# Token shift of a layer norm by DMA, its two steps on ScalarE, and another order of the attention slots

**Profile.** One profiled execution on the slowest core, in us unless ns is written; L12 is line 12 of the kernel. 1 busy time (PEld: TensorE's weight loads), 2 busy tenths in 40 slices (PEclk: granted clock), 3 DMA queues, 4 the chain that ended last, 5 costly groups with the idle time before them and its releaser, 6 DMA issues.

```text
span 1890.4 us, 85184 instructions
## 1 busy us (share of the span) xinstructions
PE 1728.1 (91%) x33584; PEld 1372.1 (73%) x33584; DVE 1614.8 (85%) x3868; ACT 1389.9 (74%) x3701; POOL 1331.2 (70%) x1226
## 2 busy tenths in 40 slices
PE   5888789999999998899998899998999998899997
PEld 3555468877777887777877678786787877778776
DVE  6887789999589998699996799996799995899985
ACT  4788668777578876687885788786678776777865
POOL 3444578888388887488885688884788883888872
PEclk9999889999999999999999999999999999999999
DMA  5000021111121111211111211110211110211111
GB/s 132 6 6 4 4 74 36 45 34 36 27 77 35 34 45 25 68 39 43 34 34 36 69 36 36 43 34 24 81 36 34 42 38 24 70 46 34 34 36 49
DMA packets 59088, 77.47 MB, mean 41 GB/s; under 512 B 16608, under 2 KB 31674, under 8 KB 57914
## 3 DMA queue, kind: packets, MB, share of 16 engines
q1 hardware_dynamic: 58938, 75.36, 15.2%
HBM read 22.63 MB, written 1.05 MB: 13 GB/s over the span
## 4 chain that ended last, share of the span: by engine, by line
PE 59%; DVE 13%; POOL 10%; issue 8%; ACT 8%; SPq 1%; DMA 0%; POOLq 0%; DVEq 0%; ACTq 0%
PE y_ps L524 9%; PE s_ps L476 8%; PE proj_ps L455 7%; PE tr_ps L465 6%; POOL qk L1520 5%; PE pv_ps L506 5%; PE proj_ps L457 4%; PE proj_ps L456 4%; ACT square L819 4%; DVE by_cos L1092 3%; PE s_ps L699 3%; DVE by_sin L1092 3%; DVE sumsq L1104 3%; PE y_ps L516 2%; POOL p_sb L1537 2%
## 5 line engine op out<-in xcount | busy, mean ns | idle before, releaser
L1513 POOL TENSOR_TENSOR qk<-by_cos,by_sin 128x512 f32<-128x512 f32 x388 | 498.4, 1285 | 199.3 <-DVE by_sin L1092 198.3
L1520 POOL TENSOR_TENSOR qk<-qk,inv_norm 128x512 f32<-128x512 f32 x388 | 404.3, 1043 | 83.0 <-ACT inv_norm L825 68.4
L819 ACT ACTIVATE square<-proj_ps 128x512 f32<-128x512 f32 x364 | 217.7, 598 | 109.7 <-PE proj_ps L457 92.6
L455 PE MATMUL proj_ps<-w_hi,x_hi 128*128 128x512 f32 x546 | 268.4, 492 | 22.8 <-DVE by_sin L1092 20.1
L1092 DVE TENSOR_TENSOR by_cos<-proj_ps,tab 128x512 f32<-128x512 f32 x364 | 249.7, 686 | 34.9 <-ACT square L819 32.9
L465 PE MATMUL tr_ps<-ident,qk 128*128 128x128 f32 x1544 | 238.7, 277 | 40.4 <-POOL qk L1520 25.8
L1104 DVE TENSOR_REDUCE sumsq<-square 128x8 f32<-128x512 f32 x388 | 262.1, 675 | 0.0
L465 PEld LDWEIGHTS tr_ps<-ident,qk 128*128 128x128 f32 x1544 | 181.0, 142 | 110.7 <-POOL qk L1520 79.2
L1092 DVE TENSOR_TENSOR by_sin<-proj_ps,tab 128x512 f32<-128x512 f32 x364 | 247.5, 680 | 0.0
L1526 POOL TENSOR_TENSOR s_sb<-s_sb,row_max 128x512 f32<-128x512 f32 x192 | 205.1, 1068 | 32.0 <-DVE row_max L1123 31.1
L457 PE MATMUL proj_ps<-w_hi,x_lo 128*128 128x512 f32 x546 | 217.5, 398 | 0.0
(11 more groups left out here) (173 smaller groups left out, 4101.0 us busy)
## 6 DMA issues: line engine op xcount, KB each, us to landing
arena<-v SPq DMA_DIRECT2D x388, 130.0 KB, 2.4
w_raw<-in_L_ffn_Wqkv SPq DMA_DIRECT2D x7, 1536.0 KB, 6.8
wo<-in_L_ffn_Wo SPq DMA_DIRECT2D x7, 512.0 KB, 4.0
w_raw<-in_L_ffn_W SPq DMA_DIRECT2D x7, 341.0 KB, 6.2
c_in<-in_ctx SPq DMA_DIRECT2D x16, 64.0 KB, 1.8
xn<-in_fside_BxS SPq DMA_DIRECT2D x1, 1024.0 KB, 6.4
out<-z SPq DMA_DIRECT2D x4, 256.0 KB, 3.0
w<-in_L_ffn_W SPq DMA_DIRECT2D x12, 64.0 KB
```

The source lines that it names most:

```text
L455: pe.matmul(ps[:], x_hi[:], w_hi[:, col], start=True, stop=False)
L819: act.activation(square[:, c % 2, :], ps[QK_AT[c] % 2][:], ACT.Square).then_inc(squared, 1)
L1513: pool.tensor_tensor(heads(qk[:, c, :]), heads(by_cos[:, c % 2, :]), heads(by_sin[:, c % 2, :])[:, :, ::-1, :], ALU.add).then_inc(qk_added, 1)
L1520: pool.tensor_tensor(ap, ap, inv_norm[:, c, :].unsqueeze(2).to_broadcast([128, 8, DH]), ALU.mult).then_inc(qk_ready, 1)
```

**Starting point.**

| | us |
|---|---|
| time, median of 3 runs | 1895.82 (1892.23 to 1895.89) |
| span of the profiled execution | 1890.4 |
| busy over the whole span | PE 1728.1, PEld 1372.1, DVE 1614.8, ACT 1389.9, POOL 1331.2 |
| busy in the 60 us from 860 to 920 (steady slots of one layer) | PE 58.44, PEld 47.93, DVE 58.18, ACT 48.17, POOL 49.51 |
| granted clock of TensorE in that stretch | 1.00 |

**Task.**

```python
def shift_tokens(t):
    a, s = jnp.split(t, 2, -1)
    s = jnp.pad(s, ((0, 0), (1, 0), (0, 0)))[:, :-1]
    return jnp.concatenate([a, s], -1)

def ffn_layer(x, g, bln, W1, b1, W2, b2):
    mu = x.mean(-1, keepdims=True)
    var = ((x - mu) ** 2).mean(-1, keepdims=True)
    xn = (x - mu) / jnp.sqrt(var + 1e-05) * g + bln
    hg = xn @ W1 + b1
    a, gate = jnp.split(hg, 2, -1)
    return a * jax.nn.gelu(gate, approximate=False) @ W2 + b2

for i in range(DEPTH):   # DEPTH = 6
    x = attn_layer(shift_tokens(x), Wqkv[i], q_scale[i], k_scale[i], Wo[i]) + x
    x = ffn_layer(shift_tokens(x), ln_g[i], ln_b[i], W1[i], b1[i], W2[i], b2[i]) + x
```

**Patch.**

- The shift of the state for the layer norm is two DMAs from z to a new tile zs, one of them a partition lower; the shift matmul, its matrix and the copy xs are gone. `bn_stats` runs once over 128 features.
- The norm is applied by ScalarE: `ln_center` writes mean minus z to zc, `ln_apply` multiplies by rstd into xn. The sign is taken back by negating the gain in `params` once.
- In TensorE's slot the output projection of T-2 comes after the first scores of T, where that of T-1 stood near the end of the slot; the second values of T-1 and the second scores of T stand next to each other; other pieces move.
- In VectorE's slot `times_sin` comes before `sum_squares` for chunk 0, and `sum_squares` before `times_sin` for chunk 3 with its clamp too; `stage` and `ln_variance` move.
- ScalarE's slot is put in an order to match, with `ln_center` after the third transposed output and `ln_apply` ahead of the last exponentials. In the feed-forward stage both tiles still open are centred and applied behind `ln_std`, between two loads of function tables. GpSimd's last slot is reordered (not shown).

```diff
         att_T = sb("att_T", [128, INNER // 128, NT])
-        xs = sb("xs", [128, 2, D // 2])
+        zs = sb("zs", [128, 2, D])
+        zc = sb("zc", [128, 2, D])
 
...
         x_att_T = sb("x_att_T", [128, NT])
-        stats = sb("stats", [128, 2, 2, 6])
+        stats = sb("stats", [128, 2, 6])
         mean_var = sb("mean_var", [128, 2, 2])
...
 
+            def shift_z(T, n, par):
+                sp.wait_ge(z_attn, T + 1)
+                sp.wait_ge(xn_ready, T - 1)
+                sp.dma_start(zs[1:128, par:par + 1, D // 2:D], z[0:127, n:n + 1, D // 2:D]).then_inc(z_shifted[par], 16)
+                sp.dma_start(zs[:, par:par + 1, 0:D // 2], z[:, n:n + 1, 0:D // 2]).then_inc(z_shifted[par], 16)
+
             sp.wait_ge(xy_full, NB)
...
                 move_v(L * NB + 1, 1)
-                with sp.Fori(1, NB // 2) as pair:
-                    move_v(L * NB + pair * 2, 0)
-                    move_v(L * NB + pair * 2 + 1, 1)
+                move_v(L * NB + 2, 0)
+                for n in range(NB - 2):
+                    shift_z(L * NB + n, n, n % 2)
+                    if n < NB - 3:
+                        move_v(L * NB + n + 3, (n + 1) % 2)
+                shift_z(L * NB + NB - 2, NB - 2, 0)
                 sp.wait_ge(y_full, L * NB + NB)
                 sp.dma_start(wo[:], t["L0_ffn_Wo"].rearrange("l (c p) d -> p (l c) d", p=128)[:, bass.ds(nxt * 8, 8), :]).then_inc(ld_wo, 16)
+                shift_z(L * NB + NB - 1, NB - 1, 1)
                 move_v(L * NB + NB, 0)
...
                 if i == 0:
-                    pe.wait_ge(xs_ready, T)
+                    pe.wait_ge(z_attn, T)
                 for j in range(4):
...
                 mm.then_inc(y_full, 1)
-
-            def shift_state(T, src):
-                pe.wait_ge(z_attn, T + 1)
-                pe.matmul(y_ps[:, 0:D // 2], shift[:], src, start=True, stop=True).then_inc(sh_full, 1)
 
...
                         pe.wait_ge(z_ready, L * NF + (NB - NF))
                     scores(T, par, 0)
+                    if behind >= 2:
+                        out_project(T - 2, L)
+                    if not first:
+                        qk_transpose(T, 2, after_x=front_on)
                     if front_on:
                         project(T + 1, 0)
-                    if behind >= 1:
-                        p_transpose(T - 1, 1)
-                    if front_on:
-                        project(T + 1, 1)
                     if first:
                         qk_transpose(T, 2)
+                    if behind >= 1:
+                        att_transpose(T - 1, 0)
+                        p_transpose(T - 1, 1)
+                    if front_on:
+                        project(T + 1, 1)
                     qk_transpose(T, 3)
-                    if behind >= 2:
-                        shift_state(T - 2, tile_of(z, n - 2, D // 2))
+                    if front_on:
+                        project(T + 1, 2)
                     if behind >= 1:
                         values(T - 1, 1 - par, 1)
-                    if front_on:
-                        project(T + 1, 2)
-                    if behind >= 1:
-                        att_transpose(T - 1, 0)
-                    scores(T, par, 1)
                     if not front_on:
                         f_transpose(0, tr_ps)
+                    scores(T, par, 1)
                     if front_on:
                         project(T + 1, 3)
...
                         qk_transpose(T + 1, 1)
                         project(T + 1, 5)
-                    values(T, par, 0)
                     if front_on and not last_front:
                         x_transpose(T + 2)
-                    if behind >= 1:
-                        out_project(T - 1, L)
-                    if front_on:
-                        qk_transpose(T + 1, 2, after_x=not last_front)
+                    values(T, par, 0)
 
                 layer_slots(pe.Fori, L, slot)
...
 
                 T, n = L * NB + NB, NB
+                out_project(T - 2, L)
                 p_transpose(T - 1, 1)
                 f_up(0, 0)
-                shift_state(T - 2, tile_of(z, n - 2, D // 2))
                 values(T - 1, 1, 1)
                 f_up(0, 1)
...
                 f_up(1, 1)
-                shift_state(T - 1, tile_of(z, n - 1, D // 2))
 
...
                 act.activation(rstd[:, par:par + 1], log_var[:, par:par + 1], ACT.Exp, scale=-0.5).then_inc(rstd_ready, 1)
+
+            def ln_center(T, par):
+                act.wait_ge(xn_ready, T - 1)
+                act.activation(zc[:, par], zs[:, par], ACT.Identity, scale=-1.0, bias=mean_var[:, par, 0:1]).then_inc(zc_ready, 1)
+
+            def ln_apply(T, n, par):
+                act.wait_ge(rstd_ready, T + 1)
+                act.wait_ge(zc_ready, T - NB + 1)
+                act.activation(tile_of(xn, n), zc[:, par], ACT.Copy, scale=rstd[:, par:par + 1]).then_inc(xn_ready, 1)
 
...
                 ln_std(T - 1, 1)
+                ln_center(T - 2, 0)
+                ln_center(T - 1, 1)
+                ln_apply(T - 2, n - 2, 0)
+                ln_apply(T - 1, n - 1, 1)
                 act.preload_act_table_set("gelu_and_others")
...
             dve.wait_ge(param_ld, N_PARAM)
+            dve.tensor_scalar(params[:, :, 0], params[:, :, 0], -1.0, None, ALU.mult).then_inc(params_signed, 1)
+            dve.wait_ge(params_signed, 1)
 
...
 
-                def ln_stats(T, n, par):
-                    dve.wait_ge(sh_full, T + 1)
-                    dve.tensor_copy(xs[:, par], y_ps[:, 0:D // 2]).then_inc(xs_ready, 1)
-                    dve.bn_stats(stats[:, par, 0], tile_of(z, n, 0, D // 2))
-                    dve.wait_ge(xs_ready, T + 1)
-                    dve.bn_stats(stats[:, par, 1], xs[:, par]).then_inc(stat_done, 1)
+                def ln_stats(T, par):
+                    dve.wait_ge(z_shifted[par], (T - par) * 16 + (32 - 16 * NB))
+                    dve.bn_stats(stats[:, par], zs[:, par]).then_inc(stat_done, 1)
 
                 def ln_variance(T, par):
-                    dve.bn_aggr(mean_var[:, par], flat(stats[:, par])).then_inc(var_ready, 1)
-
-                def ln_apply(T, n, par):
-                    dve.wait_ge(rstd_ready, T + 1)
-                    for lo, src in ((0, tile_of(z, n, 0, D // 2)), (D // 2, xs[:, par])):
-                        last = dve.scalar_tensor_tensor(tile_of(xn, n, lo, lo + D // 2), src, mean_var[:, par, 0:1],
-                                                        rstd[:, par:par + 1].to_broadcast([128, D // 2]), ALU.subtract, ALU.mult)
-                    last.then_inc(xn_ready, 1)
+                    dve.bn_aggr(mean_var[:, par], stats[:, par]).then_inc(var_ready, 1)
 
...
                     if first:
-
                         dve.wait_ge(ld_w1, L * 16)
...
                     mask(T, 0)
                     row_maxima(T, 0)
+                    if front_on:
+                        times_cos(T + 1, 0, L - 1)
+                        times_sin(T + 1, 0, L - 1)
+                        sum_squares(T + 1, 0)
                     if not front_on:
                         dve.wait_ge(ld_w, L * 16 + 16)
                         w_round(0, L + 1)
-                    if front_on:
-                        times_cos(T + 1, 0, L - 1)
-                        sum_squares(T + 1, 0)
-                        times_sin(T + 1, 0, L - 1)
+                    if behind >= 2:
+                        ln_stats(T - 2, par)
+                    if front_on:
                         clamp_norm(T + 1, 0)
-                    if behind >= 2:
-                        ln_stats(T - 2, n - 2, par)
-                    if front_on:
                         times_cos(T + 1, 1, L - 1)
                         times_sin(T + 1, 1, L - 1)
+                    if not front_on:
+                        w_round(1, L + 1)
+                    if front_on:
                         sum_squares(T + 1, 1)
-                    if behind >= 1:
-                        sums_inverse(T - 1, 1)
                     if behind >= 2:
                         dve.wait_ge(stat_done, T - 1)
                     if behind >= 1:
+                        sums_inverse(T - 1, 1)
+                    if front_on:
+                        clamp_norm(T + 1, 1)
+                    if behind >= 1:
                         normalise(T - 1, 1)
+                    mask(T, 1)
+                    if front_on:
+                        times_cos(T + 1, 2, L - 1)
                     if behind >= 2:
                         ln_variance(T - 2, par)
                     if front_on:
-                        clamp_norm(T + 1, 1)
-                    mask(T, 1)
-                    if not front_on:
-                        w_round(1, L + 1)
-                    if front_on:
-                        times_cos(T + 1, 2, L - 1)
                         times_sin(T + 1, 2, L - 1)
+                    if front_on and not last_front:
```

(100 more changed lines are left out.)

**Outcome.** The kernel now needs 3.3% more time.

The changed kernel takes 1954.40 us (median; 1951.72 to 1963.51) against 1894.32 us. The ratio is 1.0327, with a 95% interval of 1.0299 to 1.0355: 60 us slower, where 43 us faster was forecast.

The account below looks back on a forecast made before the run. TensorE was taken to bound the attention slots, VectorE close behind. 84 steady slots at -0.58 us (-49 us), border slots about -3 us and layer ends +9 us sum to -43 us: 1853 us, range 1824 to 1884 us.

Parts of the forecast that it names:

- so the statistics seldom wait: Attention slots: the shift by DMA lands about 2.4 us after issue, while mask, maxima and one rotation keep VectorE busy 3.4 us.
- the last shift, queued behind the load of wo: End of each layer: the shift queues behind the 4.0 us load; VectorE stands about 1.5 us, six times: +9 us.
- The rival: Shift takes over 6 us from addition to statistics, VectorE waits; slot 14.7 us, about 1932 us; chance of any slower 0.07.
- 13.8 us for a steady slot: Steady attention slot falls from 14.38 us; TensorE's occupied time falls from about 13.56 to 13.30 us without the shift matmul.
- VectorE's new wait for the output projection: Attention slots: VectorE must newly wait for the output projection, which now follows the scores, for some tenths of a us.
- 1.4 us a slot: VectorE loses the copy, half the statistics and both applying operations: about 1.4 us of its 13.9 us a slot.
- ScalarE had room: Attention slots: ScalarE gets two operations of about 0.28 us and has room for them.

**Why the prediction was wrong.**

**Main cause: VectorE stands in order on the shift by DMA.** The kernel became 60 us slower because the statistics of the layer norm, on VectorE, wait for the DMA that shifts the state, and it takes longer than the work ahead of them covers: 66.8 us in 95 waits. With the statistics taken from a tile that is always there, and all else of the change kept, the kernel took 1894.5 us, against 1954.4 us for the changed kernel and 1894.3 us for the one before. With the same operation moved later in VectorE's list the waits fell to 13.7 us and the time to 1905.6 us.

**The step that failed.** The prediction had the shift land about 2.4 us after its issue and counted 3.4 us of VectorE's work ahead of the statistics, "so the statistics seldom wait". The 2.4 us was the time from issue to landing of another DMA, the moves of v. What counts is the way from the addition to the statistics, 4.17 us (median of 96): 0.3 us until SyncE issues, 0.7 us because the shift is two DMAs issued one behind the other, and 3.2 us from the second issue until VectorE goes on. The steady slot covers 3.8 us of it and waits 0.36 us. The last slot of a layer has no rotations left, covers 2.2 us and waits 2 us; nothing in the sum stood for it, nor for the 0.74 us ahead of it and the 1.46 us behind it. The forecast did price the last shift, queued behind the load of wo, at 1.5 us; it waits 2.52 us (mean of six). The load itself holds the queue for 0.4 us, but the second shift DMA behind it holds it for 2.2 to 2.7 us, not 0.87 us. So 41 of the 66.8 us of waits lie in the last four statistics of each layer, where the sum had 9 us. The Trainium skill, DMA: Bandwidth & Descriptors, section Anatomy of one DMA, puts the fixed part of a DMA at about 2.0 us (fitted on another issuing path) and lays most of it on the confirmation of the write. The trace agrees as far as it shows: the second DMA of 32 KB took 0.86 us in the queue and 3.16 us in all, 2.3 us behind its queue entry.

**The queue was overlooked.** With the new norm put into the old slot orders the kernel took 2017.7 us: the addition there falls just behind the release of the four moves of v, which SyncE issues first in 2.4 us, and the way to the statistics grows to 5.8 us. In the changed kernel the moves end 0.7 us before the addition starts (899.97 and 2.60 us long; the addition at 903.23). So the new norm with the old orders cost 123 us, and with the new orders 60 us.

**The rival was near.** The prediction named this mechanism as the strongest way to a slower kernel, but asked for over 6 us from the addition to the statistics in every slot, and gave all slower outcomes a chance of 0.07. 4.17 us were enough, and the loss against the kernel before lies not in the steady slots (14.45 us against 14.38 us) but at the borders.

**The gain was too large as well.** The forecast was 13.8 us for a steady slot, from 14.38 us. Without the wait for the DMA it is 14.07 us, and the whole kernel is level with before. TensorE stops in the scores for reasons the profile calls issue: 36.1 us in 47 stops, 2.5 us in 4 before. The scores are 64 small matmuls, and in the changed order they follow the 64 small matmuls of the values. Thirty stops of 0.4 to 0.5 us (12 us) stand between the two where the loop of two slots returns. The other 16 over 0.3 us (24 us, up to 2.17 us each) stand within the scores that follow the values, three of them with four transposes between, in the slots outside the loop. Each of these 16 ends 2.2 to 2.8 us after the start of a 16 KiB packet on the DMA queue that the profile calls q8 instruction: the one at 550.49 to 552.66 us after a packet at 550.2 us. The 17 stops over 0.3 us that are left with values and scores parted end within the same 2.2 to 2.8 us. So the traces tie these stops to the fetching of instructions. The thirty at the loop's return are not of this kind: over the returns from 621.85 to 708.81 us no such packet stands between 593.0 and 742.2 us. The chain of the changed kernel at one return of the loop:

```profile
899.06 0.79 PE pv_ps L517 x53
899.85 0.39 issue
900.24 0.85 PE s_ps L487 x50
```

With the DMA wait gone, parting the two with one projection brought the time from 1894.5 to 1869.8 us and the steady slot to 13.94 us, close to the 13.8 us of the forecast. The stops at the loop's return were all gone, and the others fell from about 25 to 18.2 us. With the DMA wait still there the same edit brought nothing (1954.1 us): VectorE's wait for the DMA grew from 66.8 to 84.3 us as the stops shrank.

One more term was too small. For VectorE's new wait for the output projection the forecast allowed some tenths; it was 0.98 us each (90.3 us in 92 waits). Without the DMA wait it was still 90.0 us, so it is no part of the 60 us; with values and scores parted besides it fell to 15.6 us.

**The clock was no term of the sum.** The clock fell behind stretches in which TensorE had stood. In the last slot of the first layer it stood 1.66 us for the rotated q and k, and then 1.87 us for the attention output, which VectorE handed over late after its wait for the shift and a long rounding behind it. It also fell behind the longest stops in the scores. TensorE's timeline at both places (the 1.87 us first), and the clock of three stretches of the same kernel (us, busy us of each engine, PEclk, DMA share, GB/s):

```profile
477.46 0.66 PE L527 MATMUL y_ps<-ident,att 128*128 128x128 f32 x4 [1.87 <-DVE att L1155]
...
548.79 0.39 PE L467 MATMUL proj_ps<-w_lo,x_hi 128*128 128x512 f32 x1
549.02 0.40 PE L468 MATMUL proj_ps<-w_hi,x_lo 128*128 128x512 f32 x1
...
552.66 0.54 PE L487 MATMUL s_ps<-k_T,q_T 64*32 64x64 f32 x35 [2.17 <-issue]
...
553.53 0.63 PE L467 MATMUL proj_ps<-w_lo,x_hi 128*128 128x512 f32 x1
553.96 0.63 PE L468 MATMUL proj_ps<-w_hi,x_lo 128*128 128x512 f32 x1
```

```profile
core 0: us, PE busy (x) PEld busy (x) DVE busy (x) ACT busy (x) POOL busy (x), PEclk, DMA share, GB/s
478.00:485.00 7.00, 6.22 (x91) 5.71 (x88) 2.73 (x6) 2.76 (x7) 5.98 (x4) 0.52 0.02 4
546.00:550.00 4.00, 4.00 (x84) 2.89 (x83) 3.35 (x7) 3.56 (x11) 3.26 (x3) 1.00 0.08 23
553.00:556.00 3.00, 3.00 (x30) 2.50 (x14) 1.44 (x3) 1.12 (x2) 0.49 (x1) 0.56 0.02 5
```

The granted clock was 1.00 from 546 to 550 and 0.56 from 553 to 556, mostly at the lower of its two levels. By their starts two matmuls of a projection stand 0.23 us apart ahead of the stop and 0.43 us behind it. The time at the lower level rose from 46.7 to 118.6 us, and was 63.9 us in the run without the DMA wait. Of these 54.7 us, 34 lie between the additions 13 and 15 of the layers, where VectorE's waits are longest. At half the clock 54.7 us can cost at most 27 us, an estimate from these records. How much of the 60 us is the waits themselves and how much the clock behind them was not separated.

**What held.** VectorE was relieved by 121 us, close to the forecast's 1.4 us a slot (96 x 1.4 = 134 us), ScalarE had room (its two new operations take 0.39 and 0.40 us, not about 0.28 us), and the border of a layer did lose at the load of wo. The stretch from addition 13 to addition 15 takes 123.9 us over five layers without the DMA wait, against 130.0 us before.

**What to carry to other kernels.**

Price a DMA that hands work back to an engine from the instruction that makes its data to the instruction that uses it, with every issue ahead of it in the same queue, and lay that against the engine's list slot by slot: the last slot of a pipeline and the stage behind it can cover less than the steady slot. Where the wait shows, move the consumer later in its engine's list before anything else. Look for bursts of small matmuls that an order puts back to back, above all in code outside a loop, where instructions are still being fetched, and do not judge an edit for them while another wait still bounds the slot.

**What the runs showed of the hardware.**

- Issuing is slow enough to count: each `zs` DMA held SyncE's queue for 0.5 to 1.0 us, and four moves of v for 2.4 us, so a later DMA in that queue starts late though the DMA engines are mostly idle (their busy share is 0.17 from 600 to 700 us of the changed kernel). Behind the 512 KB load of wo, which held the queue for 0.4 us, the second `zs` DMA held it for 2.2 to 2.7 us in each of the six layers.
- TensorE stops between or within bursts of small matmuls: 47 stops, 36.1 us, up to 2.2 us long, with two bursts in a row; 18 stops, 18.2 us, with one projection between; 4 stops, 2.5 us, in the kernel before. The Trainium skill, Runtime: NRT & Kernel Launch, section Instruction fetch mechanics, says that instructions stream into the engine in blocks, that crossing one is mostly hidden, and that a taken branch out of the held window costs a stall. The trace has 107 packets of 16 KiB on the queue q8 instruction. The 16 long stops outside the loop each end 2.2 to 2.8 us after the start of one, so these crossings were not hidden. In the kernel before, with 108 such packets, three stops of over 0.3 us stood in the scores. Of the thirty 0.4 us stops at the loop's return 28 have no such packet from 3 us ahead of them to their end, so a fetch of that kind does not explain them; with a projection between the bursts there were none, and their cause is open.
- VectorE and GpSimd held each other up. In each last slot of the changed kernel a rounding of 128x1024 by VectorE takes 0.68 us, the next 1.9 to 2.6 us and the third 0.9 us. GpSimd's subtraction of the rounded weights was running at the start of every long one, and all twelve ended 0.55 us behind that subtraction (476.01 and 476.56 us here, GpSimd's line first):

```profile
473.65 2.36 POOL L1511 TENSOR_TENSOR w_lo<-w_raw,w_hi 128x1024 fp32r<-128x1024 f32 x1
...
473.95 2.61 DVE L1105 CAST w_hi<-w_raw 128x1024 fp32r<-128x1024 f32 x1
```

The time over 0.68 us adds up to 11.7 us in the changed kernel and 0.5 us before. It is not what the 60 us are: without the DMA wait it is still 9.6 us. With the old slot orders and the new norm all 18 roundings took 0.68 us.
